# A graph-attention, linear-attention and MLP layer on one core: three loads spread over message passing, identity transposes at two block seams, and one memset cut in two

**Trace summary.** One profiled execution on the slowest core, in us unless ns is written; L12 is line 12 of the kernel. 1 busy time (PEld: TensorE's weight loads), 2 busy tenths in 40 slices (PEclk: granted clock), 3 DMA queues, 4 the chain that ended last, 5 costly groups with the idle time before them and its releaser, 6 DMA issues. The chain is left out here.

```text
span 1028.6 us, 17750 instructions
## 1 busy us (share of the span) xinstructions
PE 973.7 (95%) x6683; PEld 739.4 (72%) x6683; DVE 865.8 (84%) x1244; ACT 484.2 (47%) x785; POOL 244.9 (24%) x341
## 2 busy tenths in 40 slices
PE   5999999989999999979998998999986999999997
PEld 4567665556566666668998998644436999999863
DVE  4998888615689997689899992699999999999876
ACT  1112222235466657845765874411104667667451
POOL 3010202004134884441122120010001222112006
PEclk9999999999999999999999999999997999999999
DMA  8302201026254100459999992756436999999003
GB/s 277 99 17 88 62 21 42 20 64 231 78 172 115 56 17 29 143 112 229 271 216 216 245 212 41 240 128 159 100 121 157 231 205 204 202 224 227 21 1 100
DMA packets 44495, 138.69 MB, mean 135 GB/s; under 512 B 7153, under 2 KB 12705, under 8 KB 41626
## 3 DMA queue, kind: packets, MB, share of 16 engines
q0 software_dynamic: 15952, 63.60, 30.4%
q1 hardware_dynamic: 25684, 68.73, 21.2%
q10 hardware_dynamic: 2794, 5.50, 1.5%
HBM read 66.81 MB, written 19.81 MB: 84 GB/s over the span
## 5 line engine op out<-in xcount | busy, mean ns | idle before, releaser
L1517 PE MATMUL p_sums<-h,work 125*125 (+1 forms) x1300 | 148.2, 276 | 4.8 <-ACT work L1464 4.8
L1517 PE MATMUL p_sums<-h,counts_then_work 125*125 (+1 forms) x1300 | 147.8, 275 | 4.6 <-ACT counts_then_work L1464 4.6
L1517 PEld LDWEIGHTS p_sums<-h,work 125*125 125x125 f32 x1300 | 146.9, 190 | 5.3 <-issue 5.3
L1517 PEld LDWEIGHTS p_sums<-h,counts_then_work 125*125 125x125 f32 x1300 | 146.4, 189 | 4.8 <-issue 4.8
L984 ACT ACTIVATE relu_scores<-p_scores 125x500 f32<-125x500 f32 x200 | 103.0, 593 | 79.0 <-PE p_scores L1133 79.0
L1464 ACT ACTIVATE counts_then_work<-counts_then_work,a_src_times_slope 125x1250 f32<-125x1250 f32 x80 | 106.7, 1337 | 70.6 <-DMA counts_then_work<-weights_then_logs 42.3
L1464 ACT ACTIVATE work<-work,a_src_times_slope 125x1250 f32<-125x1250 f32 x79 | 103.3, 1337 | 51.7 <-DVE work L1354 27.5
L1349 DVE SCALAR_TENSOR_TENSOR work<-weights_then_shift_rows,a_src_times_rest 128x1250 f32<-128x1250 f32 x76 | 112.6, 1516 | 7.7 <-DMA weights_then_shift_rows<-shift_rows 4.0
L1349 DVE SCALAR_TENSOR_TENSOR counts_then_work<-weights_then_shift_rows,a_src_times_rest 128x1250 f32<-128x1250 f32 x80 | 118.4, 1512 | 0.6 <-PE p_sums L1517 0.5
L1147 PE MATMUL p_heads<-relu_scores,v 125*64 125x250 f32 x800 | 95.3, 380 | 0.0
L1043 DVE CUSTOM_DVE_ANT_0 weights_then_logs<-weights_then_logs 125x1250 bf16<-125x1250 f32 x40 | 62.4, 1560 | 27.4 <-ACT weights_then_logs L966 25.1
(11 more groups left out here) (327 smaller groups left out, 1471.1 us busy)
## 6 DMA issues: line engine op xcount, KB each, us to landing
counts_then_work<-weights_then_logs POOLq DMA_DIRECT2D x48, 625.0 KB, 8.7
weights_then_shift_rows<-shift_rows SPq DMA_DIRECT2D x16, 1250.0 KB, 7.6
work<-weights_then_logs POOLq DMA_DIRECT2D x31, 625.0 KB, 8.3
weights_then_logs<-a_src_rows SPq DMA_DIRECT2D x8, 625.0 KB, 14.5
h_rows<-weights_then_logs SPq DMA_DIRECT2D x10, 451.5 KB
counts_then_work<-a_src_rows SPq DMA_DIRECT2D x7, 625.0 KB, 3.8
h<-h_rows SPq DMA_DIRECT2D x3, 1128.8 KB
weights_x<-in_L_mix_w_qkv ACTq DMA_DIRECT2D x3, 1024.0 KB, 16.9
```

The costliest lines, as they stand in the source:

```text
L1517: last = pe.matmul(p_o[i][d // PB][0:R, d % PB * OW:(d % PB + 1) * OW], p[j][0:R, d * R:(d + 1) * R], values, start=j == 0 and d % PB == 0 ...
```

**Old kernel.**

| what | us |
|---|---|
| median of 3 runs | 1027.11 |
| lowest, highest | 1026.03, 1035.28 |
| the profiled execution, its own time | 1030.65 |
| its span | 1028.6 |
| PE busy in the span | 973.7 (95%) |
| DVE busy | 865.8 (84%) |
| ACT busy | 484.2 (47%) |
| POOL busy | 244.9 (24%) |
| mean granted clock of PE | 0.982 |

**Reference program.**

```
xn = layernorm(x)
# graph attention, twice (8 heads; 128 then 64 columns a head)
h = (xn @ W1) as heads;  e = leaky_relu(a_src[src] + a_dst[dst], 0.2)
alpha = softmax of e over the edges that enter each dst (self loops added)
out[dst] = sum of alpha * h[src];   relu, then again with W2;   log_softmax
# mix
q, k, v = xn @ w_qkv;   out = layernorm(relu(q k^T / 8) v) @ w_out + b_out
x = x + gnn + mix;   x = x + ffn(layernorm(x))     # top 2 of 64 gates, one shared MLP
```

**Modification.** General path: PE transposes the identity 8 times ahead of its flag load. `attend`: the memset is cut into the part that is `cb`'s room and the rest; `clip(0)` comes between the two, and ACT waits for the rest (`room_cleared`) before its first `mask_part`. First message passing: h rows u wait for T/2 = 5 more exponents; row pair 3 no longer waits for 20 weights; W2 waits for the exponent counter at 75 of 80; PE, when done, waits for the results of head 6 and transposes the identity 12 times. `keep_clock` takes the width of the room it writes to.

```diff
--- before.py
+++ after.py
@@ -696,7 +696,7 @@
                     pe.matmul(p_cnt[1][0:1, 0:2], onec[:, :], tally[:, :], start=True, stop=True).then_inc(tally_done, 1)
 
 
-def general_path(nc, s, cnt, CT):
+def general_path(nc, s, cnt, CT, ident):
 
     T, ET, N = s.T, s.ET, s.N
     COLS = [(k * 4 * R, min(4 * R, (T - 4 * k) * R)) for k in range(3)]
@@ -753,6 +753,7 @@
                             last.then_inc(used, 1)
                     bracket(pe, False).then_inc(done, 1)
 
+            keep_clock(pe, p[0], ident, 8)
             guarded(pe, flag, program)
 
         @block.vector
@@ -852,6 +853,7 @@
         kept_stored, pair0_loaded = sem("w_centred_stored"), sem("h1_pair0_loaded")
         x_loaded, x_stored = ([sem(f"x_{n}{i}") for i in range(2)] for n in ("loaded_for_bias", "plus_bias_stored"))
         heads_stored = [sem(f"heads_stored{i}") for i in range(2)]
+        room_cleared = sem("mask_room_cleared")
         cb_ready, mask_T_done, mask_half, mask_ready, turns, count_chain = (sem(n) for n in (
             "counts_bf16_ready", "mask_T_done", "mask_half_out", "mask_ready", "see_turns", "count_chain"))
         pool_chain = sem("mix_pool_chain")
@@ -960,6 +962,7 @@
                 act.wait_ge(mask_T_done, 2 * t + half + 1)
                 if t == 0 and half == 0:
                     act.wait_ge(tiny_ready, 1)
+                    act.wait_ge(room_cleared, 1)
                 if half == 0 and t >= 2:
                     act.wait_ge(mask_stored[t % 2], 32 * (t // 2))
                     act.wait_ge(see_done, (t - 1) * H)
@@ -1092,9 +1095,11 @@
                     first_log_counts(j)
 
             self_loops(0)
-            dve.memset(arena[96:128, H * N:T * N], 0.0)
+            count(dve.memset(arena[96:128, H * N:H * N + N // 2], 0.0))
+            clip(0)
+            count(dve.memset(arena[96:128, H * N + N // 2:T * N], 0.0))
+            dve.sem_inc(room_cleared, 1)
             count(dve.memset(as8[96:128, :, :], 0.0))
-            clip(0)
             for t in range(T):
                 for h in range(H):
                     if t + 1 < T:
@@ -1219,8 +1224,9 @@
 
 def keep_clock(pe, unused, ident, times):
 
+    w = unused.shape[0]
     for _ in range(times):
-        pe.transpose(unused[:, 0:128], ident[:, :], ident[:, :])
+        pe.transpose(unused[:, 0:128], ident[:, 0:w], ident[:, :])
 
 
 class Opened:
@@ -1269,7 +1275,7 @@
         s.sems.begin_at(T, used)
         s.sems.begin_at(2 * T, sums_out)
         if first:
-            h1_dram, pair0, w2, W2, last_heads, opened = first
+            h1_dram, pair0, w2, W2, last_heads, opened, ident = first
             h1_loaded, w2_loaded = sem("h1_loaded"), sem("w2_loaded")
             s.sems.begin_at(16, *rows_loaded)
             READY = 3
@@ -1308,12 +1314,12 @@
                         sp.wait_ge(h1_loaded, 32 * (u - 1))
                     else:
                         sp.wait_ge(last_heads, 16)
+                    sp.wait_ge(exponents_ready, (2 * u - 1) * T + T // 2)
                     by_rows(sp, h1_loaded, haug[:, u, :, :].rearrange("p t w -> p (t w)"), h1_dram[u].rearrange("r t w -> r (t w)"))
                     sp.wait_ge(exponents_ready, 2 * u * T)
-                    if u == 1:
-                        sp.wait_ge(weights, 2 * T)
                     load(2 * u + 1, 1)
                 sp.wait_ge(used, 3 * T)
+                sp.wait_ge(exponents_ready, H * T - T // 2)
                 sp.dma_start(W2, w2.rearrange("(k p) n -> p k n", p=128)).then_inc(w2_loaded, 16)
                 sp.wait_ge(w2_loaded, 16)
             else:
@@ -1549,6 +1555,8 @@
                     pe.wait_ge(h1_loaded, 32 * u)
                     for i in range(2):
                         head(u, i, kept)
+                pe.wait_ge(sums_out, (H + 1) * T)
+                keep_clock(pe, p_o[0][0], ident, 12)
             else:
                 for n, turn in enumerate(f.turns):
                     for k, (_, raw, w) in enumerate(turn):
@@ -2301,7 +2309,7 @@
                             a["L0_gnn_att_dst1"], a["L0_gnn_W2"], a["L0_gnn_att_src2"], a["L0_gnn_att_dst2"], arena, arena2, weights,
                             QK, V, CT, ident, identb, adcol1, w2att, h1_dram, rows1)
                     s.sems.start_over()
-                    general_path(nc, s, cnt, CT)
+                    general_path(nc, s, cnt, CT, ident)
                 s.sems.start_over()
                 last_heads, opened = s.sems.keep("last_heads_stored"), Opened()
                 attend(nc, s, a["x"], a["L0_mix_ln_gamma"], a["L0_mix_ln_beta"], a["L0_mix_w_out"], a["L0_mix_b_out"], QK, V, CT, weights, arena,
@@ -2313,7 +2321,7 @@
                 with nc.sbuf_tensor("h1", [R, H // 2, T, 2 * W1A], F32) as h1:
                     gat_sums(nc, s, 1, s.C1, h1,
                              lambda u, i, d: h1[:, ds(u, 1), d, i * W1A:i * W1A + s.C1].rearrange("p a c -> p (a c)"),
-                             as8, as2, shift_rows, logs, tiles, rows, (h1_dram, pair0, a["L0_gnn_W2"], w2_sb, last_heads, opened))
+                             as8, as2, shift_rows, logs, tiles, rows, (h1_dram, pair0, a["L0_gnn_W2"], w2_sb, last_heads, opened, ident))
                 s.sems.start_over()
                 with nc.sbuf_tensor("h2", [R, H // 2, T, 2 * W2A], F32) as h2, ExitStack() as late:
                     def late_sb(name, shape, dt=F32):
```

**Estimate beforehand.** PE was taken to bound attend and message passing. Gains of 3.2 (attend), 2.2 (message passing, 6.5 - 4.3) and 1.3 (second layer) sum to 6.7 us off the 1027.11 median: 1020.4 us, range 1015.0 to 1028.0.

**Outcome.** New time over old: 0.9939, so faster.

| | before | after |
|---|---|---|
| median, 13 runs each | 1027.11 us (1023.88 to 1038.99) | 1022.91 us (1020.22 to 1026.86) |
| ratio | | 0.9939, 95% interval 0.991 to 0.9968 |
| profiled execution, and its span | 1030.65, 1028.6 us | 1021.58, 1019.7 us |
| mean granted clock in it | 0.982 | 0.987 |

One execution of after, at 5693 us, is left out of its spread. The forecast was 1020.4 in 1015.0 to 1028.0. The medians differ by 4.2 us, a ratio of 0.9959; the ratio in the table lies near that of the means (1029.4 and 1023.3 us, 0.9941), since before has more long executions. Either is less than the 1% that the prediction took for what a measurement can tell, but the interval is clear of 1. The two profiled spans differ by 8.9 us, more than the medians do, and the experiments show why.

The account below looks back on a forecast made before the run.

Parts of the forecast that it names:

- Attend, forecast 3.2: Attend's opening: full clock and no clip wait end the second 16 scores at 233.3 instead of 236.5, gaining 3.2 us.
- I take 2.4 GHz from the start on: Attend's opening: with PE's idle time cut in two, summing to about 2.3 us, the clock stays at full speed.
- it is through some 2 us before PE asks now ... I count nothing: Attend: POOL's weights' product for `centre` is ready some 2 us before PE asks, so no loss is counted.
- Attend is then PE's, so the 3.2 us stay: Rest of attend: PE sets its length, so the 3.2 us won at the opening last to its end.
- The clear in two parts: Attend's opening: clipping after a quarter of the memset removes PE's 1.06 us wait for the clipped tile.
- The stall of head 4: First message passing: later h rows 3 remove PE's 4.57 us stall and 1.9 us of half speed, gaining 6.5 us.
- this alone is worth 0: First message passing: removing DVE's 3.99 us wait for row pair 3 gains 0, as PE waits for nothing from 487 to 562.
- Row pair 3, forecast a cost of 4.3: First message passing, head 1: issued early, it delays the tile 5 add 2.4 us, plus 1.9 of half speed.
- rival A: First message passing: row pair 3 slips in without harm, the 4.3 us unpaid; 11.0 us gained, 1016.1 us; chance 0.17.
- W2 later, forecast 0: End of first message passing: loading W2 later gains 0; at worst it ends the block by 0 to 2 us.
- E: End of first message passing: W2 ends the block, 1022.4 us; a correction counted within the forecast's chance of 0.45.
- The twelve transposes, forecast a gain of 1.3 at no cost: Second layer's opening: idle falls from 3.20 to 1.8 us, full clock, fourth group of turns 1.3 us sooner; cost 0.

Follow-up runs that it names:

- e10: The changed kernel, unchanged, profiled a second time: 1023.25 us over 12 runs, ratio 0.9948 to the kernel before.
- e4: The changed kernel with the rows of h issued right behind their row pair again: 1023.18 us, ratio 0.9942 to the kernel before.
- e5: The changed kernel with the mask's room cleared in one part again, the first clip behind it: 1023.63 us, ratio 0.9962 to the kernel before.
- e2: The changed kernel with the three loads of the first message passing where they were before: 1026.44 us, ratio 0.9978 to the kernel before.
- e3: The changed kernel with the wait for 20 weights ahead of row pair 3 put back: 1021.93 us, ratio 0.9947 to the kernel before.
- e6: The changed kernel without GpSimd's ten output bias additions in attend, so bias is missing from x: 1021.86 us, ratio 0.9952 to the kernel before.
- e11: The kernel before with both sets of identity transposes (8 and 12) alone: 1028.37 us, ratio 0.9989 to the kernel before.
- e9: The kernel before, unchanged, profiled a second time: a single execution, 1034.85 us, span 1032.6.
- e12: The kernel before with only W2's load put off to the middle of the last head: 1027.42 us, ratio 0.9993 to the kernel before.
- e7: The kernel before without GpSimd's output bias additions in attend, so bias is missing from x: 1024.60 us, ratio 0.9975 to the kernel before.
- e1: The changed kernel without the 8 and the 12 identity transposes, loads and memset as changed: 1023.78 us, ratio 0.9951 to the kernel before.
- e8: The changed kernel with more identity transposes where PE idles ahead of half-clock stretches: 1023.89 us, ratio 0.9949 to the kernel before.

**Why the prediction was right, and where it was not.**

The time fell inside the range and 2.5 us from the forecast, but not by the forecast's terms. The sum had 3.2 for attend, 2.2 for message passing and 1.3 for the second layer. Pair by pair, the profiles give 0.5 and 1.3 up to the end of attend (openings 448.26 and 447.79, 447.48 and 446.14), 5.4 and 3.4 for message passing, and 2.5 and 0.4 for the second layer. Too much in one place and too little in another cancelled: that the total is near is in part luck.

**Attend, forecast 3.2: two steps failed.** The first is "I take 2.4 GHz from the start on". The cost was right to the safe side: the eight cost nothing, not 0.5. But PE's idle time of 0.82 + 0.83 was followed by half speed in after, e10, e4 and e5 and by full speed in e2, e3 and e6, all with the same eight transposes; in e11 they ran into the half speed themselves (1.73 us instead of 1.11). My argument, that 2.3 us idle is less than the 2.55 that did no harm, took idle time for the cause and rested on one execution: the same stall was 2.92 us in e9 and 1.96 in e2, and both were followed by half clock (100 records in 12.94 and 12.93 us).

The second step is what bounds the gain, clock or no clock: "it is through some 2 us before PE asks now ... I count nothing", of GpSimd's product. A slack of 2 us can't let 3.2 us through. The product was ready at 255.48 in before and at 255.52 in after, and PE, which asked at 257.81, can't gain more than 2.3. In the three profiles with full clock PE waited 1.14 to 1.18 us for it. So at this point the change is worth 2.2 us against the first profile of before and 1.6 between the second pair, with half clock as with full. PE's wait for ACT behind the new `room_cleared`, 0.46 us in e2, goes under in the same wait. Behind it "Attend is then PE's, so the 3.2 us stay" failed in after, where the two clip waits took 1.70 us; with one of 0.33, as in e10, or none, as in e2, the lead stayed.

**The clear in two parts, in that sum with its wait of 1.06.** The wait went, as said. By e5 nothing of it reaches the end of attend; e9 didn't have it, as its first 16 scores took 3.70 us instead of 2.62.

**The stall of head 4, forecast 6.5: the place is right, the cause half of it, the size that of one execution.** The tile 9 add lands in 9.1 us, close to the forecast's 9.6, and PE waits for nothing from 499 to 631. Over all fourteen profiles this add takes 14.2 to 15.6 us in the seven with h rows 3 beside row pair 6, and 9.0 to 9.8 in the seven without. But how long PE waits hangs also on when DVE lets the add be issued:

| profile | DVE's wait for row pair 3 | add of head 4, tile 9: issued | landed after | PE's wait |
|---|---|---|---|---|
| before | 3.99 | 550.85 | 14.5 | 4.57 |
| before, again (e9) | none | 548.61 | 15.2 | 2.45 |
| e11 | 2.05 | 549.48 | 14.7 | 2.31 |
| e12 | 0.86 | 549.67 | 15.2 | 1.67 |
| e7 | none | 547.21 | 15.6 | 1.32 |
| e4 | none | 545.91 | 15.1 | 0.70 |
| e2 | 0.93 | 547.48 | 14.2 | none |
| after | none | 547.38 | 9.1 | none |

In the six that have it, the wait ends 1.6 us behind the landing. So the step "this alone is worth 0", of DVE's 3.99 us, is wrong for before as it stood: PE waits for nothing between 487 and 562, but DVE's lateness reaches the add for which PE waits at 562. That it does is read from the issue times, and no run has row pair 3 early and nothing else. With the h rows late there is no stall for it to feed, and there it is worth nothing (e3, which has 1.10 us of that wait). The half speed behind the stall, which the forecast put at 1.9 us, costs 1.7 by the 2.46 us that a tile takes at full clock behind a wait (e4, e12), and it follows only in before and e9. A profile with the largest wait gave 6.5; those of e9, e11, e12 and e7 would give 4.1, 2.3, 1.7 and 1.3.

**Row pair 3, forecast a cost of 4.3: wrong, and rival A right in the main.** The add behind which it was put landed in 15.6 us instead of 15.2, not 2.4 us later, and PE's stalls in head 1 sum to 2.50 against 2.55. The adds issued next did pay: 16.8 us instead of 13.9 for the one of tile 7, and 15.5, 14.3 and 13.2 instead of 11.8, 10.5 and 9.3 for the three behind it. The first of them is what PE waits 0.84 us for at 492.36 (1.48 in e10); the others had slack. The error lies in spreading the load's work over an add issued 9 us ahead of it.

**W2 later, forecast 0: right.** It landed in 20.7 us beside fewer adds, and E didn't come about.

**The twelve transposes, forecast a gain of 1.3 at no cost: right.** The fourth group came 1.62 us sooner. e1 takes the twelve away and gives the 6.01 us back. In all nine profiles with the twelve the second layer opens at full speed (its first ten transposes in 1.26 to 1.28 us); of the five without, only e9 does (the others 2.28 to 2.32). So the transposes hold the clock there, but they buy less on the average than one pair shows, since before can open at full speed too. The ratio of the transposes alone, 0.9989, can't be told from 1.

**Which part carries the change.** The first message passing lasts, in us:

| loads | profiles | length |
|---|---|---|
| as before | before, e9, e11, e7, e2 | 192.1, 191.3, 190.4, 189.5, 188.9 |
| W2 late alone | e12 | 190.0 |
| W2 late, row pair 3 early, h rows with their pair | e4 | 188.1 |
| h rows late (row pair 3 early but in e3, W2 late) | after, e10, e1, e3, e8, e6, e5 | 186.7, 187.9, 187.8, 187.1, 186.4, 186.4, 186.2 |

Every profile with the changed loads is shorter than every one with the old ones, whatever the transposes and the clear: the loads shorten this block, by some 3.5 us between the means of the first and last rows. The medians of the whole time say the same less sharply. The kernels that have h rows later than their row pair (after, e10, e1, e3, e5) lie at ratios of 0.9939 to 0.9962; those with all loads as before (e2, e11) at 0.9978 and 0.9989, and e12 at 0.9993. e4, at 0.9942, belongs by its time to the first group. The intervals, some 0.003 to either side, don't split the set, and e4's block is 0.2 us from the nearest of the last row: how much of the gain is the h rows' and how much row pair 3's stays open.

**What stays open.** Why the clock falls behind one seam in one execution and not in the next, and how much the transposes win on the average.

**A version that beats both** wasn't found. e3, the change without its early row pair, has the lowest median of the kernels that compute all of the output, 1021.93 us, but its interval covers the full change.

**What to carry to other kernels.**

Before an idle time, a clock level or a stall of some microseconds goes into a sum, profile the same kernel twice: here a second look would have shown the 4.57 us stall at 2.45 and the half-speed opening at full speed. Keep a long load that is not yet needed out of the moment when another large load is issued; the adds behind both are what the consumer waits for. And "this engine is full, so what it wins stays won" has to be looked up in the stretch after the gain. A rival chain that is through 2 us before it is asked for caps the gain at 2 us, as GpSimd's product did here, and a second engine that is just as full, as VectorE in attend, can take the rest. An engine's wait that costs nothing where it stands can still delay what it issues later: DVE's 3.99 us in head 2 came out in PE's stall in head 4.

**What the runs showed of the hardware.**

- The time of most of these kernels follows their clock. Over the twelve executions of e10 the mean granted clock and the time have a correlation of -0.94 (worked out from their list): 1020.2 us of span at 0.986, 1024.4 at 0.983, 1028.7 at 0.979. It isn't so for all: over the ten of e4 it is -0.48, over the ten of e2 -0.08.
- A higher mean clock isn't time won. e8, with 100 more identity transposes, has the highest mean clock of all kernels, 0.992 over its ten executions, where e10 has 0.985, at the same time to within 1 us. That the transposes keep the clock up where nothing was to be done would explain it; it isn't shown.
- A row pair issued behind adds that are already under way left the one issued 9 us ahead almost as it was (15.6 us, where it took 15.2 before), made the next four 2.9 to 3.9 us longer, and took 13.8 us to land itself, where row pair 6, with h rows behind it, took 7.4.
- One GpSimd addition of 125x512 that starts just ahead of a VectorE maximum over two SBUF inputs makes this last 2.5 us instead of 1.46, and GpSimd's share of the span, 24% in before, gives no hint of it.
